# Two layer seams recast as token-block pipelines inside the neighbouring stages

### Which function is being tuned?

```python
def _layernorm(x, axis=-1, eps=1e-05):
    m = jnp.mean(x, axis=axis, keepdims=True)
    v = jnp.var(x, axis=axis, keepdims=True)
    return (x - m) / jnp.sqrt(v + eps)
...
def _dequant(qw, qz, sc, g_idx):       # W[i,j] = sc[g[i],j] * (wq[i,j] - (zq[g[i],j] + 1))
...
w_gu = _dequant(qweight_gu, qzeros_gu, scales_gu, g_idx_gu)
inter = jnp.einsum('bsh,hf->bsf', x, w_gu)
gate, up = (inter[..., :INTER], inter[..., INTER:])
h = jax.nn.silu(gate) * up
w_d = _dequant(qweight_down, qzeros_down, scales_down, g_idx_down)
return jnp.einsum('bsf,fh->bsh', h, w_d)
...
x = L0_attn_resid
x = x + _layernorm(_L0_attn_ref(_layernorm(x), Wq, Wk, Wv, Wo))
x = x + _layernorm(_L0_ffn_ref(_layernorm(x), ...))
x = x + _layernorm(_L1_attn_ref(_layernorm(x), ...))
x = x + _layernorm(_L1_ffn_ref(_layernorm(x), ...))
```

### What was edited?

- The two seams of layer 0 become a class `Seam` with a method for each engine, that takes one block of 128 tokens per step. Seam s1 now runs in one stage with the Wo product (`finish_layer0`), and VectorE takes its first statistics and its first normalisation from PSUM. Seam s2 runs at the end of the stage of the feed-forward.
- The tables of the feed-forward are made in `finish_layer0`: the one-hot matrices from indices turned by TensorE; the low part of the scales is stacked under the high part in one tile (rows 32 and up under rows 0 and up, zero points at rows 64 and up), so that one select matmul takes both parts. The first tile of weights is loaded and unpacked there too.

```diff
+class Seam:
+    RING = 4
+    def gpsimd(self, pool, b):
+        r = b % self.RING
+        pool.wait_ge(self.x_loaded[r], 16 * (b // self.RING + 1))
+        pool.wait_ge(self.normed, b + 1)
+        pool.tensor_tensor(self.x_new[:, r, :], self.x_new[:, r, :], self.x_in[:, r, :], ALU.add).then_inc(self.x_ready, 1)
+    def scalar(self, act, s):
+        if s < TB:
+            self.root(act, 0, s)
+        if not last and 0 <= s - 1 < TB:
+            self.root(act, 1, s - 1)
...
+        b = s - 1
+        if 0 <= b < TB:
+            act.wait_ge(self.shifted[1], b + 1)
+            if b >= 2:
+                act.wait_ge(self.turned, b - 1)
+            act.activation(self.xn[:, b % 2, :], self.x_new[:, b % self.RING, :], ACT.Identity, scale=self.rstd[1][:, b:b + 1],
+                           bias=self.shift[1][:, b:b + 1]).then_inc(self.xn_ready, 1)
+        b = s - 2
+        if 0 <= b < TB:
+            act.wait_ge(self.turned, b + 1)
+            act.activation(self.turned_to[0][:, :, b * P:(b + 1) * P], self.turn_banks[b % 2][:, :].rearrange("p (k t) -> p k t", k=KT),
+                           ACT.Copy).then_inc(self.hi, 1)
+    def vector(self, dve, s):
+        if s < TB:
+            self.ready(dve, s)
+            self.statistics(dve, 0, s, self.out(s))
+        if not last and 0 <= s - 1 < TB:
+            dve.wait_ge(self.x_ready, s)
+            self.statistics(dve, 1, s - 1, self.x_new[:, (s - 1) % self.RING, :])
+        if s < TB:
+            dve.wait_ge(self.rooted[0], s + 1)
+            dve.reciprocal(self.rstd[0][:, s:s + 1], self.std[0][:, s:s + 1]).then_inc(self.inverted[0], 1)
...
+            dve.tensor_scalar(self.x_new[:, s % self.RING, :], self.out(s), self.mv[0][:, s, 0:1], self.rstd[0][:, s:s + 1],
+                              ALU.subtract, ALU.mult).then_inc(self.normed, 1)
...
+        if 0 <= s - 1 < TB:
+            self.inverse(dve, 1, s - 1)
+        b = s - 2
+        if 0 <= b < TB:
+            dve.wait_ge(self.hi, b + 1)
+            cols = slice(b * P, (b + 1) * P)
+            dve.tensor_tensor(self.turned_to[1][:, :, cols], self.turn_banks[b % 2][:, :].rearrange("p (k t) -> p k t", k=KT),
+                              self.turned_to[0][:, :, cols].bitcast(F32), ALU.subtract).then_inc(self.lo, 1)
...
+def finish_layer0(core, consts, xh, xl, ctxn, wo_h, wo_l, x_src, x_dst, tables, io):
...
+            def _(pool):
+                pool.memset(hots[:, :, :], 0.0).then_inc(hots_zero, 1)
+                pool.memset(sel_gu[:, :, :].bitcast(F32), 0.0).then_inc(sel_zero, 1)
...
+                pool.wait_ge(scale_hi, 2)
+                pool.wait_ge(scale_lo, 1)
+                pool.tensor_tensor(sel_gu[32:32 + GU_GROUPS, :, :].rearrange("g s n -> g (s n)"), scale_gu,
+                                   sel_gu[0:GU_GROUPS, :, :].bitcast(F32).rearrange("g s n -> g (s n)"), ALU.subtract).then_inc(scale_lo, 1)
+                pool.wait_ge(scale_lo, 2)
+                for b in range(TB):
+                    way.gpsimd(pool, b)
...
+            def _(dve):
+                for n in range(KT):
+                    low(n)
+                dve.wait_ge(zq_loaded, 32)
+                zero_bits(zq_gu[64:64 + GU_GROUPS, :], bits_gu, 0, NIBBLES)
+                for n in range(KT, 2 * KT):
+                    low(n)
+                zero_bits(zq_dn[96:96 + GROUPS, :], bits_dn, 0, NIBBLES)
...
+                dve.tensor_scalar(sel_gu[64:64 + GU_GROUPS, :, :].rearrange("g s n -> g (s n)"), bits_gu, 1.0, None, ALU.add).then_inc(zeros_set, 1)
+                dve.tensor_scalar(sel_dn[64:64 + GROUPS, :], bits_dn, 1.0, None, ALU.add).then_inc(zeros_set, 1)
...
+                step(lambda c, g: dve.tensor_copy(idf[c, :], ids[c, :]))
+                step(lambda c, g: dve.tensor_scalar(wrap[c, :], idf[c, :], 0.0, g, ALU.is_lt, ALU.mult))
...
+                for s in range(TB + 2):
+                    way.vector(dve, s)
+                    if s == TB - 1:
+                        dve.wait_ge(raw_loaded, 9 * 16)
+                        dve.tensor_scalar(nibble[:, 0, :], raw[:, 0, :], shift[:, 0:1], 15, ALU.logical_shift_right,
+                                          ALU.bitwise_and).then_inc(unpacked, 1)
...
+                project(0)
+                project(1)
+                pe.wait_ge(at_lo, 8)
+                pe.wait_ge(id_step, 8)
+                pe.transpose(at_banks[0][:, 0:HALF // 8], wrap[:, :], ident[0:HALF // 8, 0:HALF // 8]).then_inc(ids_turned, 1)
+                project(2)
...
@@ swiglu @@
+                for s in range(TB + 2):
+                    if TB // 2 <= s < TB:
+                        add(FT - 1, s)
+                    way.vector(dve, s)
...
-                            pe.matmul(zo, hot, zero_gu[:, :, cols], start=True, stop=True)
-                            pe.matmul(so, hot, sch_gu[:, :, cols], start=True, stop=False)
-                            mm = pe.matmul(so, hot, scl_gu[:, :, cols], start=False, stop=True)
+                            pe.matmul(zo, zero_gu[0:64 + GD, (2 * c + i) * P:(2 * c + i + 1) * P], sel_gu[0:64 + GD, :, cols], start=True, stop=True)
+                            mm = pe.matmul(so, hot[0:32 + GD, :], sel_gu[0:32 + GD, :, cols], start=True, stop=True)
```

More of the change, by code:

```diff
@@ L240, in _, with __init__, tiles, load @@
                     t.then_inc(turned, 1)
+class Seam:
+    RING = 4
+    def __init__(self, core, name, consts, x_src, x_dst, out, ready, tiles, turned_to=None, turn_banks=None):
+        self.ident, _, self.eps, _ = consts
+        self.src = x_src.rearrange("(b p) d -> b p d", p=P)
+        self.dst = x_dst.rearrange("(b p) d -> b p d", p=P)
+        self.out, self.ready, self.turn_banks, self.turned_to = out, ready, turn_banks, turned_to
+        self.x_in, self.x_new, self.xn, self.small = tiles
+        small = lambda n, i: self.small[:, n * TB * 6 + i * TB:n * TB * 6 + (i + 1) * TB]
+        self.stats = [self.small[:, 2 * TB * 6 + i * TB * 6:2 * TB * 6 + (i + 1) * TB * 6].rearrange("p (b s) -> p b s", s=6) for i in range(2)]
+        self.mv = [self.small[:, i * TB * 6:i * TB * 6 + 2 * TB].rearrange("p (b s) -> p b s", s=2) for i in range(2)]
+        self.std = [small(i, 2) for i in range(2)]
+        self.rstd = [small(i, 3) for i in range(2)]
+        self.shift = [small(i, 4) for i in range(2)]
+        sem = lambda n: core.sem(f"{name}_{n}")
+        self.x_loaded = [sem(f"x_loaded{i}") for i in range(self.RING)]
+        self.stored = [sem(f"stored{i}") for i in range(self.RING)]
+        self.summed = [sem(f"summed{i}") for i in range(2)]
+        self.spread = [sem(f"spread{i}") for i in range(2)]
+        self.rooted = [sem(f"rooted{i}") for i in range(2)]
+        self.inverted = [sem(f"inverted{i}") for i in range(2)]
+        self.shifted = [sem(f"shifted{i}") for i in range(2)]
+        self.normed, self.x_ready, self.xn_ready = sem("normed"), sem("x_ready"), sem("xn_ready")
+        self.turned, self.hi, self.lo = sem("turned"), sem("hi"), sem("lo")
+    SMALL = 4 * TB * 6
+    @staticmethod
+    def tiles(sb):
+        return (sb("x_in", [P, Seam.RING, D])[:, :, :], sb("x_new", [P, Seam.RING, D])[:, :, :],
+                sb("xn", [P, 2, D])[:, :, :], sb("small", [P, Seam.SMALL])[:, :])
+    def load(self, sp, b):
+        if b >= self.RING:
+            sp.wait_ge(self.x_ready, b - self.RING + 1)
+        sp.dma_start(self.x_in[:, b % self.RING, :], self.src[b]).then_inc(self.x_loaded[b % self.RING], 16)
+    def sync(self, sp):
+        for b in range(TB):
+            if b + self.RING < TB:
+                self.load(sp, b + self.RING)
+            sp.wait_ge(self.x_ready, b + 1)
+            sp.dma_start(self.dst[b], self.x_new[:, b % self.RING, :]).then_inc(self.stored[b % self.RING], 16)
+        for i in range(self.RING):
+            sp.wait_ge(self.stored[i], 16 * (TB // self.RING))
+    def gpsimd(self, pool, b):
[3 more added lines that the diff above has]
+        pool.tensor_tensor(self.x_new[:, r, :], self.x_new[:, r, :], self.x_in[:, r, :], ALU.add).then_inc(self.x_ready, 1)
+    def root(self, act, i, b):
+        act.wait_ge(self.spread[i], b + 1)
+        act.activation(self.std[i][:, b:b + 1], self.mv[i][:, b, 1:2], ACT.Sqrt, bias=self.eps[:, 0:1]).then_inc(self.rooted[i], 1)
+    def scalar(self, act, s):
+        last = self.turned_to is None
+        if s < TB:
+            self.root(act, 0, s)
+        if not last and 0 <= s - 1 < TB:
+            self.root(act, 1, s - 1)
+        if last:
+            return
+        b = s - 1
[10 more added lines that the diff above has]
+                           ACT.Copy).then_inc(self.hi, 1)
+    def statistics(self, dve, i, b, x):
+        dve.bn_stats(self.stats[i][:, b, :], x).then_inc(self.summed[i], 1)
+        dve.wait_ge(self.summed[i], b + 1)
+        dve.bn_aggr(self.mv[i][:, b, :], self.stats[i][:, b, :]).then_inc(self.spread[i], 1)
+    def inverse(self, dve, i, b):
+        dve.wait_ge(self.rooted[i], b + 1)
```

(100 more changed lines are left out.)

224 lines of the change are left out of this document (151 added, 73 removed).

### What does the profiler show before the change?

One profiled execution on the slowest core, in us unless ns is written; L12 is line 12 of the kernel. 1 busy time (PEld: TensorE's weight loads), 2 busy tenths in 40 slices (PEclk: granted clock), 3 DMA queues, 4 the chain that ended last, 5 costly groups with the idle time before them and its releaser, 6 DMA issues. The chain is left out here.

```text
span 1936.7 us, 28058 instructions
## 1 busy us (share of the span) xinstructions
PE 1698.7 (88%) x8961; PEld 1327.8 (69%) x8961; DVE 1063.3 (55%) x2265; ACT 790.7 (41%) x1735; POOL 636.2 (33%) x617
## 2 busy tenths in 40 slices
PE   4979999954999938999999999999999999999675
PEld 3845565543777726877787877878778778778553
DVE  3477777246555563645545545545455455455644
ACT  3137777631222223534443444444344335344331
POOL 3023222123333232532532543533334425233311
PEclk9979999976999968999999999999999999999878
DMA  3621211022111031000000010000000000000212
GB/s 110 147 45 41 37 18 19 2 90 66 35 47 28 0 109 38 23 6 28 22 6 27 22 32 2 27 27 6 22 27 22 5 27 22 16 0 12 74 47 87
DMA packets 69415, 68.91 MB, mean 36 GB/s; under 512 B 10039, under 2 KB 46523, under 8 KB 69308
## 3 DMA queue, kind: packets, MB, share of 16 engines
q1 hardware_dynamic: 69322, 67.87, 12.8%
HBM read 53.80 MB, written 13.63 MB: 35 GB/s over the span
## 5 line engine op out<-in xcount | busy, mean ns | idle before, releaser
L1073 POOL TENSOR_TENSOR a_probs<-a_probs,a_rinv 128x128 f32<-128x128 f32 (+7 forms) x256 | 285.6, 1147 | 636.1 <-DVE a_rinv L1264 636.1
L1282 DVE TENSOR_TENSOR a_pt_l<-bank,a_pt_h 128x256 fp32r<-128x256 f32 (+1 forms) x448 | 222.7, 499 | 412.4 <-ACT a_pt_h L1185 391.5
L1185 ACT ACTIVATE a_pt_h<-bank 128x256 fp32r<-128x256 f32 (+1 forms) x448 | 199.0, 444 | 570.6 <-PE bank L1423 569.7
L1227 DVE CUSTOM_DVE_ANT_0 a_probs<-slot,mask 128x1024 f32<-128x1024 f32 (+7 forms) x256 | 193.0, 754 | 67.4 <-PE slot L246 59.5
L709 DVE CUSTOM_DVE_ANT_0 a_junk<-slot,mask 128x128 f32<-128x128 f32 (+7 forms) x256 | 181.1, 752 | 58.8 <-PE slot L736 57.3
L1423 PE MATMUL bank<-ident,a_probs 128*128 128x128 f32 x1152 | 202.4, 276 | 11.3 <-POOL a_probs L1073 5.7
L1147 ACT ACTIVATE a_probs<-a_probs,a_low 128x1024 f32<-128x1024 f32 (+7 forms) x256 | 197.6, 775 | 25.7 <-DVE a_low L1227 24.7
L246 PE MATMUL bank<-a_pt_h,a_vh 128*128 128x256 f32 (+1 forms) x448 | 178.9, 399 | 15.6 <-DVE a_vl L1220 15.6
L684 ACT ACTIVATE a_pt<-bank 128x512 f32<-128x512 f32 (+3 forms) x384 | 161.4, 499 | 56.6 <-PE bank L763 54.0
L1423 PEld LDWEIGHTS bank<-ident,a_probs 128*128 128x128 f32 x1152 | 143.1, 141 | 43.5 <-DVE a_pt_l L1282 10.4
L246 PE MATMUL slot<-a_kh,a_qh 128*128 128x512 f32 (+3 forms) x384 | 139.1, 362 | 37.3 <-DVE a_ql L1220 14.1
(11 more groups left out here) (252 smaller groups left out, 3686.5 us busy)
## 6 DMA issues: line engine op xcount, KB each, us to landing
wq_raw<-in_L_attn_w_q SPq DMA_DIRECT2D x32, 256.0 KB
a_wo_raw<-in_L_attn_w_o SPq DMA_DIRECT2D x32, 256.0 KB
x_after<-acc SPq DMA_DIRECT2D x6, 1024.0 KB
s_x_in<-x_after SPq DMA_DIRECT2D x6, 1024.0 KB, 5.6
f_raw<-in_L_ffn_qweight_gu SPq DMA_DIRECT2D x80, 64.0 KB, 2.2
a_q_stack<-q_parts SPq DMA_DIRECT2D x30, 128.0 KB
f_raw<-in_L_ffn_qweight_down SPq DMA_DIRECT2D x10, 256.0 KB, 3.3
q_first<-q_parts SPq DMA_DIRECT2D x18, 128.0 KB, 4.6
```

Source lines behind the costliest of these rows:

```text
L1073: pool.tensor_tensor(block_of(u, b), block_of(u, b), rinv[:, u % NB, b:b + 1].to_broadcast([P, width(u, b)]), ALU.mult).then_inc(norm_done, 1)
L1185: act.activation(pt_h[:, n % 4, c:HALF], tbank[n % 2][:, c:HALF], ACT.Copy).then_inc(pt_hi, 1)
L1227: dve.tensor_tensor_reduce(block_of(u, b), slot_of(n)[:, 0:w], mask[:, T - w:T], 1.0, 3e38, ALU.add, ALU.min, low[:, i, b:b + 1]).then_inc ...
L1282: dve.tensor_tensor(pt_l[:, n % 4, c:HALF], tbank[n % 2][:, c:HALF], pt_h[:, n % 4, c:HALF].bitcast(F32), ALU.subtract).then_inc(pt_lo, 1)
```

### How long did it take before?

| | |
|---|---|
| median of 3 runs | 1936.86 us (1936.44 to 1938.11) |
| profiled execution: its time, its span | 1938.44 us, 1936.7 us |
| TensorE busy | 1698.7 us, 88% of the span |
| VectorE busy | 1063.3 us, 55% |
| ScalarE busy | 790.7 us, 41% |
| GpSimd busy | 636.2 us, 33% |
| mean granted TensorE clock | 0.949 of full speed |

### What was expected?

The prediction took TensorE to bound the feed-forward loop and VectorE's chain the seams. Its terms summed as 1936.9 - 15 - 7 + 9 = 1924 us, with a range of 1914 to 1936 us.

### Faster or slower?

The kernel needs nearly the same time, 0.40% less.

The changed kernel takes 1930.47 us (median of 6 runs, 1926.93 to 1931.85), the kernel before 1937.48 us (1936.20 to 1939.29) on the same chip: a ratio of 0.9960, with a 95% interval of 0.9949 to 0.9972. That is 7.0 us less.

The account below looks back on a forecast made before the run.

Parts of the forecast that it names:

- The way from layer 0's attention to the first gate product: From the end of layer 0's attention to the first gate product: 92.8 us falls to 75 to 80, 15 us saved.
- That stall: Ahead of the first seam: VectorE's copies and scalings stand still while GpSimd subtracts scales, within 17 to 22 us of work.
- the second one: Feed-forward loop: five of 15 select matmuls of a tile go, saving 7 us of TensorE time over 11 tiles.
- The second seam: Behind the feed-forward loop: eight steps, about 43 us against 30 before, starting at 686 instead of 690.3; 9 us lost.
- The strongest way to the other side: Both seams: steps take 7 us instead of 5.2, costing 29 us, ending at 1953; slower by over 0.2% had chance 0.10.

### Why the prediction came out near, and where its sum was wrong

1924 us was forecast, between 1914 and 1936, and 1930.47 us was measured, 7.0 us less than before. The direction came out right by luck. Of the three terms of the sum (15 us saved on the way to the feed-forward, 7 us saved in its loop, 9 us lost in the seam behind it) the second had the wrong sign; a gain in code that is not touched was missing, and the two nearly cancel.

- **The main cause of the measured gain is none that the prediction names.** VectorE's loop in the attention of layer 1 has 306 instructions. The change adds 44 instructions on VectorE ahead of it, so the loop begins at instruction 1105 of VectorE's program instead of 1061. In its old place VectorE rested 2.7 us at each of six turns while instructions were fetched; in the new place it doesn't, and layer 1 takes 6.9 us less by the traces. Forty-four memsets that do nothing, put into the kernel before, brought 1930.23 us; 212 of them in the kernel after, which put the loop into a place like the old one, brought 1938.15 us, a ratio to the kernel before of 0.9999 (0.9990 to 1.0008). So with the loop in a bad place in both kernels the change as a whole gains nothing that can be measured; with the loop in a good place in both it is the same (0.9964 and 0.9960 of the kernel before).
- **The way from layer 0's attention to the first gate product** was to gain 15 us; it gained 11.1 (92.8 to 81.7). The seam itself took the 43 us that were forecast (43.0 measured), in part by luck: its steps took 4.8 us and not 5.2, but VectorE rested 2.1 us for a Wo product in the third step, which the forecast did not have. The seam began later than forecast, 23 us into the stage where 17 to 22 were said, since VectorE stood still while GpSimd subtracted the scales (eight small shifts took 5.71 us instead of 0.96). That stall was foreseen; with the subtraction cut up and moved behind the first adds the kernel took 1923.51 us.
- **The step that failed is the second one**: "five of 15 select matmuls of a tile go", 7 us over 11 tiles. These selects are the matmuls that spread the group tables over a tile of weights; by the forecast's own prices (0.12 us for 256 columns, 0.23 for 512) the five are 7.8 us over 11 tiles. The matmuls went, and the loop became 2.9 us longer (216.2 to 219.1). The price of a select was read from neighbours with equal rows, 0.12 us apart; the merged selects take 74 and 42 rows in turn, and each change between them costs TensorE 0.19 us, a cost that the forecast did not have. Before, six selects of 4 rows each had one change in and one out. From the last product before the selects of a chunk to the first behind them it is now 1.38 us instead of 1.22, and with 19 chunks in the loop that is 3.0 us, which accounts for the loss. Grouping the same selects by their rows took the loop to 211.6 us, and giving every select 128 rows took it to 202.7 us and the kernel to 1909.04 us. That last loop is 13.5 us shorter than the one before the change, as it lacks the five selects and also the changes of rows that the kernel before had; no run shows what the five are worth by themselves. The Trainium skill, TensorEngine Tiling (Array Packing), section Tiling Modes, Key Properties, says that a change of the tiling mode drains TensorE. The 0.19 us agree with that if matmuls of 42 rows run in another mode than those of 74 and 128, which no run here shows.
- **The second seam** was to cost 9 us and cost 7.1 (35.1 to 42.2). The mechanism was the one named, VectorE's wait inside each step for ScalarE's normalised block and high part: 1.36 us in nearly every step. Taking the low part one step later removed that wait, and the kernel took 1912.33 us with a second seam of 34.0 us. Putting the old seam back alone gave 1919.99 us.
- **The strongest way to the other side**, a step of 7 us, did not come: steps took 4.8 us in the first seam and 4.5 to 5.3 us in the second.

What stays open: the kernels with grouped selects and with the old second seam gained some 2 to 4 us more in layer 1 than their edits explain. Their traces have layer 1 at the lower clock (1.2 of 2.4 GHz) for 75.5 and 73.6 us, where the kernel after has 82.5; why it fell less often is not known. Also open is which places of a loop are good beyond the four that were timed.

### What carries over to other kernels?

Count TensorE's changes between matmuls of few and of many rows, and not only its matmuls: six selects of 4 rows in a block were cheaper than four of 74 and 42 rows in turn, and padding them all to 128 rows with zeros was cheapest. In a software pipeline an engine should not come back in the same step for a result that goes over another engine: taking it one step later cut each seam by 7 to 8 us without an instruction more. Where a change moves the time of code that it leaves alone, pad the instruction stream with work that does nothing before crediting the change: here the padding was worth the whole measured gain.

### What did the runs show of the hardware that was not expected?

A change between matmuls of 74 rows and of 42 rows cost TensorE 0.19 us at the full clock, more than a whole 256-column select (0.12 us). A VectorE loop of 306 instructions was fetched anew at each turn, in packets of 8192 bytes with 2.7 to 3.0 us of rest, when it began at instruction 1061, 1189 or 1317, and not at all when it began at 1105; that was worth 7 us of 1937. Eight shifts on 10 partitions took 5.71 us beside one GpSimd subtraction and 0.96 us without it.
